# A new order inside one tile: Scalar's |h| ahead of the norms, the rounding of x a tile later

## The chip, the cores and the metric

The kernel runs on one core of a Trainium2 chip. The metric is the device time of one launch in microseconds (us), the median of several runs; the kernel before takes 1549.27 us (three runs, 1548.06 to 1551.54). Engines are named as in the profile: PE (TensorE, matmuls), PEld (its weight loads), DVE (VectorE), ACT (ScalarE), POOL (GpSimd) and SP (which here only issues DMAs).

## The reference

A linear state-space layer with a gated input, then a gated feed-forward network whose operands are all rounded to a 4-bit grid in blocks of 16; each is added to its input and normalised.

```python
u  = gelu(x @ W_u.T + b_u) * sigmoid(x @ W_g.T + b_g)
uB = u @ Bm.T
s_t = s_{t-1} @ A.T + uB_t ;  y_t = s_t @ Cm.T + D          # scan over 512 steps
x1 = layernorm(x + y)
def q(v):            # blocks of 16 along the last dimension
    scale = max(max(abs(v)) / 6, 1e-12)
    return GRID[searchsorted(MID, abs(v / scale))] * sign(v) * scale   # GRID 0,.5,1,1.5,2,3,4,6
h   = silu(q(x1) @ q(w_gate).T) * (q(x1) @ q(w_up).T)       # 256 -> 704
out = layernorm(x1 + q(h) @ q(w_down).T)                    # 704 -> 256
```

The input is 32 sequences of 512 tokens of 256 numbers.

## The kernel before, in words

The program has three blocks, one after the other. `scan_block` and `carry_block` (the first 470 us) prepare the weights and run the scan in chunks of 32 steps. `tile_block`, where the change lies, takes the 16384 tokens in 128 tiles of 128 tokens and runs the feed-forward network on them, while it also moves the scan's state on from step to step.

Every matmul is made exact enough by splitting one operand into a high and a low part: `xT_hi`/`xT_lo` for x, `hT_hi`/`hT_lo` for h, `S_hi`/`S_lo` for the state. So each product costs three matmuls.

`tile_block` is a software pipeline written out by hand. Each engine has a function `iteration(m, at)`, called once for each tile number N, and each works in that one pass on different tiles, named by their offset from N:

- `new` (N+4): PE makes y from the state (L1266, function `output`), DVE adds it to x (L1494), ACT squares for the first norm (L1360).
- `quant` (N+3): ACT applies the first norm (L1383, semaphore `x1_ready`), DVE takes the maximum of each block (L1470) and the reciprocal scales (L1474, L145, L1482), POOL scales x into `x_grid` (L1211), ACT writes its magnitude `x_mag` (L1433) into a half of PSUM bank NS, and DVE rounds it: up with a line of `round_up` (L135) and back into `x_q` (L1517, semaphore `x_grid_ready`).
- `rescaled` (N+2): POOL multiplies `x_q` by its unit (L1193).
- `nxt` (N+1): PE transposes `x_q` (L1240), ACT copies `xT_hi` (L1389), DVE makes `xT_lo` (L1467).
- `mid` (N): PE's gate and up products (L1248: 12 matmuls of 512 columns and 6 of 384), ACT's silu (L1420), DVE's product h and its block maximum (L1504, L1507), unit and reciprocal (L145, L1522).
- `prev` (N-1): DVE scales h (L1461), ACT takes |h| (L1399), DVE rounds it up and back (L135, L150), POOL multiplies by the unit (L1201, L1205).
- `old` (N-2): PE transposes h (L1240), ACT copies `hT_hi` (L1375 the last 256 columns, L1393 the first 512), PE subtracts it (L1320), ACT copies the rest `hT_lo` (L1408), PE does the down product (L1344, L1347).
- `late` (N-3) and `done` (N-4): residual sum (L1455) and second norm (L1402), then the store.

POOL's L1222 to L1228 make both norms' factors (`norm_ready`).

Each engine works strictly through its own list; the engines meet at semaphores. The state's group half is stepped by PE in every second tile (L1257, function `step`, called by `advance`): I call these *step tiles*, and the others, which hold the y product L1266 instead, *project tiles*. After two steps the new state of a group is split: ACT copies `S_hi` (L1380) and POOL subtracts to `S_lo` (L1188), in two of eight tiles. PE's step writes the other half of bank NS, the bank where `x_mag` lies, so it may only start when DVE has finished reading `x_mag`:

```python
need(pe, s_new_ready, 4 * sm + 2 * g + half)
need(pe, x_grid_ready, t.n - 1)              # t is new, so this counts tiles up to N+2
step(sm, g, half).then_inc(step_ready, 1)
```

Of the kernel before, what the change touches and what calls it, by code (L numbers as in the profile page):

```python
# [24 lines left out]
P = 128  # L25
# [910 lines left out]
def tile_block(nc, allocator, sem, bank, w_pair, r_even, ident, Dbc, A2_hi, A2_lo, CC_hi, CC_lo, x_tok,  # L936
               last_state, guT_hi, guT_lo, wdT_hi, wdT_lo, wd_tail, x_rows, out_rows):
    with ExitStack() as stack:
# [229 lines left out]
        def _(pool):  # L1168
# [6 lines left out]
            def iteration(m, at):  # L1175
# [8 lines left out]
                if new.live and new.closes is not None:  # L1184

                    sm, g = new.closes
                    pool.wait_ge(s_new_hi, 2 * sm + g + 1)
                    pool.tensor_tensor(S_lo[:, :, group_cols(g)], local(sm, g), S_hi[:, :, group_cols(g)].bitcast(F32),  # L1188
                                       ALU.subtract).then_inc(s_new_lo, 1)
# [164 lines left out]
        def _(act):  # L1354
# [8 lines left out]
            def iteration(m, at):  # L1363
# [5 lines left out]
                if quant.live or done.live:  # L1369
                    act.wait_ge(norm_ready, norms)  # L1370
# [6 lines left out]
                if new.live and new.closes is not None:  # L1377
                    sm, g = new.closes
                    act.wait_ge(s_new_ready, 4 * sm + 2 * g + 2)
                    act.activation(S_hi[:, :, group_cols(g)], local(sm, g), ACT.Copy).then_inc(s_new_hi, 1)  # L1380
                if quant.live:

                    act.activation(row(quant), row(quant), ACT.Identity,  # L1383
                                   bias=norm[:, before, 0, 1:2], scale=norm[:, before, 0, 0:1]).then_inc(x1_ready, 1)
# [6 lines left out]
                if old.live:  # L1391
                    act.wait_ge(turned_a, old.n + 1)
                    act.activation(hT_hi[:, 0:4, :], bank[:, HT_A, :].rearrange("p (c t) -> p c t", t=P),  # L1393
                                   ACT.Copy).then_inc(hT_hi_ready, 1)
                if prev.live:
                    act.wait_ge(h_scaled, prev.n + 1)

                    need(act, turned_a, prev.n)
                    act.activation(h_mag, h_of(prev), ACT.Abs, scale=ROUND).then_inc(h_mag_ready, 1)  # L1399
                if done.live:  # L1400

                    act.activation(row(done), row(done), ACT.Identity,  # L1402
                                   bias=norm[:, before, 1, 1:2], scale=norm[:, before, 1, 0:1]).then_inc(out_ready, 1)
# [37 lines left out]
        def _(dve):  # L1441
# [6 lines left out]
            def iteration(m, at):  # L1448

                new, quant, nxt, mid, prev, late = (Tile(m, at, n) for n in (AHEAD, AHEAD - 1, 1, 0, -1, -JOIN))  # L1450
# [12 lines left out]
                if quant.live:  # L1463
                    dve.wait_ge(x1_ready, quant.n + 1)
                if nxt.live:
                    dve.wait_ge(xT_hi_ready, nxt.n + 1)
                    dve.tensor_tensor(xT_lo[:, nxt.parity], bank[:, HT_B, XT_AT:512].rearrange("p (c t) -> p c t", t=P),  # L1467
                                      xT_hi[:, nxt.parity].bitcast(F32), ALU.subtract).then_inc(xT_lo_ready, 1)
                if quant.live:
# [7 lines left out]
                if prev.live:  # L1477
                    dve.wait_ge(h_mag_ready, prev.n + 1)
                    round_up(dve, h_of(prev), h_mag, h_rounded)
# [29 lines left out]
                if quant.live:  # L1509
                    dve.wait_ge(x_mag_ready, quant.n + 1)  # L1510
                    round_up(dve, x_grid, x_mag, x_rounded)
# [3 lines left out]
                if quant.live:  # L1515
                    dve.wait_ge(x_rounded, quant.n + 1)
                    dve.scalar_tensor_tensor(x_q[:, quant.parity, :], x_mag, STEP_MIN, x_grid, ALU.max, ALU.subtract,  # L1517
                                             reverse1=True).then_inc(x_grid_ready, 1)
# [33 lines left out]
```

## Time and profile before

| | before |
|---|---|
| median of three runs | 1549.27 us |
| the profiled execution, own time | 1550.26 us |
| its span, first to last instruction | 1548.4 us |
| busy: PE, PEld, DVE, ACT, POOL | 1501.2, 1317.9, 1211.1, 924.6, 685.1 us |
| granted TensorE clock, mean | 0.991 |
| tile stage | from about 471 us to the end |

Busy times are sums over the span. A matmul's row lasts longer than its share of PE, because matmuls overlap: the spacing of starts tells what PE delivers. In the tile stage the row PE of the 40 slices stands at 9 throughout, DVE at 9, ACT at 7 and POOL at 5 or 6.

### The profile page before, as it was taken

What the parts mean: (1) busy time and instruction counts of PE and PEld (TensorE: products, weight loads), DVE (VectorE), ACT (ScalarE), POOL (GpSimd) and SP (SyncE); (2) the same over time, 40 slices, a digit from 0 to 9 for tenths busy, and PEclk for the clock granted to TensorE, in tenths of its full rate; (3) what the DMA queues carried; (4) which work ended last, traced back from release to release, by engine and by line L of the source; (5) the groups of instructions that cost most, each with busy time, mean ns of one, the idle gap of its engine ahead of it and who ended that gap; (6) DMA issues with size and microseconds to landing.
All of it is one profiled execution on the core that took longest, in us unless ns stands there. A gap on an engine that the chain in (4) does not pass through costs nothing.

```text
span 1548.4 us, 29450 instructions
## 1 busy us (share of the span) xinstructions
PE 1501.2 (97%) x8754; PEld 1317.9 (85%) x8754; DVE 1211.1 (78%) x2785; ACT 924.6 (60%) x2094; POOL 685.1 (44%) x1176
## 2 busy tenths in 40 slices
PE   6999999999978999999999999999999999999997
PEld 5788888888866988988989989989988988989886
DVE  3555666665436998999999999999999999999885
ACT  3333333343424776776776776676777777777765
POOL 1001010110005566566556556555665665665663
PEclk9999999999998999999999999999999999999999
DMA  4011111111000000000000000000000000000000
GB/s 148 28 41 41 41 41 41 43 38 55 14 24 1 21 22 28 26 22 27 24 24 24 24 24 24 24 27 21 24 27 20 24 27 22 22 27 24 25 25 25
DMA packets 48928, 46.69 MB, mean 30 GB/s; under 512 B 4336, under 2 KB 48624, under 8 KB 48880
## 3 DMA queue, kind: packets, MB, share of 16 engines
q1 hardware_dynamic: 48192, 45.96, 9.6%
q8 instruction: 25, 0.41, 0.1%
q10 hardware_dynamic: 688, 0.13, 0.1%
q14 instruction: 23, 0.19, 0.0%
HBM read 29.30 MB, written 16.78 MB: 30 GB/s over the span
## 4 chain that ended last, share of the span: by engine, by line
DVE 28%; POOL 16%; issue 14%; ACT 7%; PE 4%; POOLq 0%; DVEq 0%; ACTq 0%; DMA 0%
DVE h_q L150 6%; POOL h_q L1205 5%; POOL x_grid L1211 4%; DVE xT_lo L1467 3%; DVE x_tok L1470 2%; POOL h_q L1201 2%; POOL x_tok L1226 2%; DVE x_grid L135 2%; DVE x_tok L135 2%; ACT bank L1433 2%; DVE x_first L1461 2%; DVE x_tok L1522 2%; DVE x_tok L1474 2%; PE bank L1248 2%; ACT r_even L1383 2%
## 5 line engine op out<-in xcount | busy, mean ns | idle before, releaser
L1248 PE MATMUL bank<-guT_hi,xT_hi 128*128 128x512 f32 (+1 forms) x768 | 299.5, 390 | 0.0
L1248 PE MATMUL bank<-guT_hi,xT_lo 128*128 128x512 f32 (+1 forms) x768 | 287.8, 375 | 0.0
L1248 PE MATMUL bank<-guT_lo,xT_hi 128*128 128x512 f32 (+1 forms) x768 | 286.6, 373 | 0.0
L1201 POOL TENSOR_TENSOR h_q<-h_q,x_tok 128x64 f32<-128x64 f32 x128 | 37.6, 294 | 368.1 <-DVE h_q L150 368.1
L1344 PE MATMUL bank<-wdT_hi,hT_hi 128*128 128x256 f32 x640 | 180.9, 283 | 2.1 <-ACT hT_lo L1408 2.0
L1205 POOL TENSOR_TENSOR h_q<-h_q,x_tok 128x704 f32<-128x704 f32 x128 | 178.4, 1393 | 10.0
L1344 PE MATMUL bank<-wdT_hi,hT_lo 128*128 128x256 f32 x640 | 181.1, 283 | 0.0
L1344 PE MATMUL bank<-wdT_lo,hT_hi 128*128 128x256 f32 x640 | 180.9, 283 | 0.0
L305 POOL TENSOR_TENSOR r_even<-x_tok,Dbc 128x1024 f32 x14 | 33.8, 2413 | 324.5 <-PE bank L340 324.5
L1248 PEld LDWEIGHTS bank<-guT_lo,xT_hi 128*128 128x128 f32 x768 | 145.4, 189 | 21.7
L1248 PEld LDWEIGHTS bank<-guT_hi,xT_lo 128*128 128x128 f32 x768 | 144.5, 188 | 22.1
L494 ACT ACTIVATE u<-bank,bias_u 128x512 f32<-128x512 f32 x64 | 44.2, 690 | 199.2 <-PE bank L320 199.2
L1248 PEld LDWEIGHTS bank<-guT_hi,xT_hi 128*128 128x128 f32 x768 | 145.2, 189 | 18.2
L594 DVE SCALAR_TENSOR_TENSOR u<-gate,u 128x512 f32<-128x512 f32 x64 | 46.5, 727 | 140.3 <-ACT gate L498 140.3
L1360 ACT ACTIVATE squares<-r_even,x_tok 128x256 bf16 (+1 forms) x248 | 128.3, 517 | 31.6 <-DVE r_even L1494 16.7
L1240 PE MATMUL bank<-ident,h_q 128*128 128x128 f32 x768 | 126.8, 275 | 4.4 <-POOL h_q L1205 4.1
L1375 ACT ACTIVATE hT_hi<-bank 128x256 fp32r<-128x256 f32 x128 | 49.4, 386 | 135.0 <-POOL x_tok L1228 129.3
L1408 ACT ACTIVATE hT_lo<-bank 128x256 fp32r<-128x256 f32 (+1 forms) x256 | 111.7, 491 | 30.6 <-PE bank L1320 30.6
L1344 PEld LDWEIGHTS bank<-wdT_hi,hT_hi 128*128 128x128 f32 x640 | 121.7, 190 | 3.4 <-ACT hT_lo L1408 3.4
L1344 PEld LDWEIGHTS bank<-wdT_hi,hT_lo 128*128 128x128 f32 x640 | 122.3, 191 | 0.0
L1344 PEld LDWEIGHTS bank<-wdT_lo,hT_hi 128*128 128x128 f32 x640 | 121.9, 190 | 0.0
L1433 ACT ACTIVATE bank<-x_grid 128x256 f32<-128x256 f32 x128 | 49.6, 388 | 114.2 <-POOL x_grid L1211 114.1
(207 smaller groups left out, 4410.4 us busy)
## 6 DMA issues: line engine op xcount, KB each, us to landing
out_dram<-r_even SPq DMA_DIRECT2D x124, 128.0 KB, 1.7
x_tok<-in_L_attn_x_dram SPq DMA_DIRECT2D x30, 512.0 KB, 3.6
r_even<-in_L_attn_x_dram SPq DMA_DIRECT2D x60, 128.0 KB, 2.1
r_even<-in_L_attn_x_dram SPq DMA_DIRECT2D x2, 512.0 KB, 5.6
w_all<-in_L_ffn_w_down_dram SPq DMA_DIRECT2D x1, 704.0 KB, 7.7
w_all<-in_L_ffn_w_gate_dram SPq DMA_DIRECT2D x1, 640.0 KB, 5.5
w_all<-in_L_ffn_w_up_dram SPq DMA_DIRECT2D x1, 640.0 KB, 6.6
x_first<-in_L_attn_x_dram SPq DMA_DIRECT2D x4, 128.0 KB, 2.1
```

What stands on the lines that cost most here:

```text
L135: dve.scalar_tensor_tensor(grid, mag, STEP_MIN, grid, ALU.max, ALU.add).then_inc(ready, 1)
L150: dve.scalar_tensor_tensor(mag, mag, STEP_MIN, grid, ALU.max, ALU.subtract, reverse1=True).then_inc(ready, 1)
L1201: pool.tensor_tensor(blocks16(h_q[:, INNER:KCH * P]), blocks16(h_mag[:, INNER - KLAST:INNER]), spread(h_unit[:, prev.parity, (INNER - KLAS ...
L1205: pool.tensor_tensor(blocks16(h_mag), blocks16(h_mag), spread(h_unit[:, prev.parity, :], P, INNER), ALU.mult).then_inc(h_q_ready, 1)
L1211: pool.tensor_tensor(blocks16(x_grid), blocks16(row(quant)), spread(x_inv, P, DIM), ALU.mult).then_inc(x_scaled, 1)
L1240: return pe.matmul(out, block, ident[:, :], start=first, stop=last, is_transpose=True)
L1248: mm = pe.matmul(flat[:, a:b], x[:, kh, :], w[:, kh, a:b], start=i == 0, stop=i == len(todo) - 1)
L1344: pe.matmul(bank[:, FFN, 0:DIM], a[:, c, :], w[:, c, :], start=c == 0 and i == 0, stop=False)
L1360: act.activation(squares[:, :], x, ACT.Square, bias=sums[:, now, which:which + 1], scale=-float(DIM), accum_out=var[:, now, which:which + ...
L1375: act.activation(hT_hi[:, 4:KCH, :], bank[:, HT_B, 0:2 * P].rearrange("p (c t) -> p c t", t=P), ACT.Copy).then_inc(hT_hi_ready, 1)
L1408: act.activation(part, bank[:, b, 0:part.shape[1]], ACT.Copy).then_inc(hT_lo_ready, 1)
L1433: act.activation(x_mag, x_grid, ACT.Abs, scale=ROUND).then_inc(x_mag_ready, 1)
```

## The change

The same instructions are issued in another order on three engines; PE's and SP's lists are the same. In ACT's pass |h| (now L1385) moves up, before the norm's factors are waited for; `xT_hi` (L1379) and the first piece of `hT_hi` (L1373) are ahead of that wait too; `S_hi` (L1399) comes after the first norm (L1394). In DVE's pass the rounding of x is that of `rescaled` (N+2) instead of `quant` (N+3): its round-up comes before `xT_lo`, its round-off (L1478, which signals `x_grid_ready`) after h's round-up and after the wait for `x1_ready`, and x's maximum (L1481) after that. POOL makes `S_lo` in the pass after the one in which the group closed. No wait in PE's code is changed.

```diff
 # POOL
-                if new.live and new.closes is not None:
-                    sm, g = new.closes
+                if quant.live and quant.closes is not None:
+                    sm, g = quant.closes
                     pool.wait_ge(s_new_hi, 2 * sm + g + 1)
                     pool.tensor_tensor(S_lo[:, :, group_cols(g)], ...
 # ACT: the pieces in their new order
+                if old.live:    # wait turned_b; hT_hi[:, 4:KCH]
+                if nxt.live:    # wait turned_b; xT_hi
+                if prev.live:   # wait h_scaled, turned_a; h_mag
                 if quant.live or done.live:
                     act.wait_ge(norm_ready, norms)
+                if old.live:    # wait turned_a; hT_hi[:, 0:4]
+                if quant.live:  # first norm -> x1_ready
                 if new.live and new.closes is not None:   # S_hi
 # DVE
-                new, quant, nxt, mid, prev, late = ...
+                new, quant, rescaled, nxt, mid, prev, old, late = ...
                 ...                                       # L1455 residual, L1461 h scaled
-                if quant.live:
-                    dve.wait_ge(x1_ready, quant.n + 1)
+                if rescaled.live:
+                    dve.wait_ge(x_mag_ready, rescaled.n + 1)
+                    round_up(dve, x_grid, x_mag, x_rounded)
                 if nxt.live:                              # xT_lo
+                if prev.live:
+                    dve.wait_ge(h_mag_ready, prev.n + 1)
+                    round_up(dve, h_of(prev), h_mag, h_rounded)
+                if quant.live:
+                    dve.wait_ge(x1_ready, quant.n + 1)
+                if rescaled.live:
+                    dve.wait_ge(x_rounded, rescaled.n + 1)
+                    dve.scalar_tensor_tensor(x_q[:, rescaled.parity, :], x_mag, STEP_MIN, x_grid, ALU.max,
+                                             ALU.subtract, reverse1=True).then_inc(x_grid_ready, 1)
                 if quant.live:                            # x's maximum, scales
...
-                if quant.live:                            # after h's maximum
-                    dve.wait_ge(x_mag_ready, quant.n + 1)
-                    round_up(dve, x_grid, x_mag, x_rounded)
...
-                if quant.live:                            # after h's unit
-                    dve.wait_ge(x_rounded, quant.n + 1)
-                    dve.scalar_tensor_tensor(x_q[:, quant.parity, :], ...
```

DVE, from the product h of a project tile into the next (step) tile. Before:

```order
L1504 TENSOR_TENSOR x_tok<-bank,x_tok 128x704
L1507 TENSOR_REDUCE x_tok<-x_tok 128x44
L135 SCALAR_TENSOR_TENSOR x_grid<-bank,x_grid 128x256
L145 TENSOR_SCALAR x_tok<-x_tok 128x44
L1517 SCALAR_TENSOR_TENSOR x_q<-bank,x_grid 128x256
L1522 RECIPROCAL x_tok<-x_tok 128x44
L1455 SCALAR_TENSOR_TENSOR x_first,x_tok<-bank,x_first 128x256
L1461 SCALAR_TENSOR_TENSOR x_tok<-x_tok 128x704
L1467 TENSOR_TENSOR xT_lo<-bank,xT_hi 128x256
L1470 TENSOR_REDUCE x_tok<-r_even 128x16
```

Now the same stretch (L1512 is the product h, L1462 the scaling, L1478 the round-off of x):

```order
L1512 TENSOR_TENSOR x_tok<-bank,x_tok 128x704
L1515 TENSOR_REDUCE x_tok<-x_tok 128x44
L145 TENSOR_SCALAR x_tok<-x_tok 128x44
L1523 RECIPROCAL x_tok<-x_tok 128x44
L1456 SCALAR_TENSOR_TENSOR x_first,x_tok<-bank,x_first 128x256
L1462 SCALAR_TENSOR_TENSOR x_tok<-x_tok 128x704
L135 SCALAR_TENSOR_TENSOR x_grid<-bank,x_grid 128x256
L1469 TENSOR_TENSOR xT_lo<-bank,xT_hi 128x256
L135 SCALAR_TENSOR_TENSOR x_tok<-h_q,x_tok 128x704
L1478 SCALAR_TENSOR_TENSOR x_q<-bank,x_grid 128x256
L1481 TENSOR_REDUCE x_tok<-r_even 128x16
```

The two roundings of x have moved from between h's maximum and reciprocal into the next pass, where the round-off stands behind h's round-up.

ACT, the start of a step tile's pass. Before (L1433 is `x_mag`, the last of the pass ahead):

```order
L1433 ACTIVATE bank<-x_grid 128x256
L1375 ACTIVATE hT_hi<-bank 128x256
L1383 ACTIVATE r_even<-r_even,x_tok 128x256
L1389 ACTIVATE xT_hi<-bank 128x256
L1393 ACTIVATE hT_hi<-bank 128x512
L1399 ACTIVATE h_q<-x_first 128x704
L1402 ACTIVATE r_even<-r_even,x_tok 128x256
L1408 ACTIVATE hT_lo<-bank 128x256
```

Now:

```order
L1433 ACTIVATE bank<-x_grid 128x256
L1373 ACTIVATE hT_hi<-bank 128x256
L1379 ACTIVATE xT_hi<-bank 128x256
L1385 ACTIVATE h_q<-x_first 128x704
L1390 ACTIVATE hT_hi<-bank 128x512
L1394 ACTIVATE r_even<-r_even,x_tok 128x256
L1402 ACTIVATE r_even<-r_even,x_tok 128x256
L1408 ACTIVATE hT_lo<-bank 128x256
```

|h| stands third instead of fifth, and the first norm (L1383, now L1394) stands behind |h| and the large piece of `hT_hi`.

POOL around the split of the state. Before, in a project tile's pass:

```order
L1228 TENSOR_TENSOR x_tok<-x_tok 128x4
L1182 TENSOR_TENSOR r_even<-r_even,Dbc 128x256
L1188 TENSOR_TENSOR S_lo<-w_pair,S_hi 128x2x256
L1193 TENSOR_TENSOR x_q<-x_q,x_tok 128x256
L1201 TENSOR_TENSOR h_q<-h_q,x_tok 128x64
```

Now, in the step tile's pass that follows it:

```order
L1228 TENSOR_TENSOR x_tok<-x_tok 128x4
L1188 TENSOR_TENSOR S_lo<-w_pair,S_hi 128x2x256
L1193 TENSOR_TENSOR x_q<-x_q,x_tok 128x256
L1201 TENSOR_TENSOR h_q<-h_q,x_tok 128x64
L1205 TENSOR_TENSOR h_q<-h_q,x_tok 128x704
```

`S_lo` has changed to the pass that holds no L1182.

## Rows read from the trace of the kernel before

**Rows 1.** Windows: us, busy time of each engine (instructions), granted clock, DMA.

```profile
600.00:1400.00 800.00, 796.63 (x4952) 719.28 (x4951) 726.79 (x1796) 570.57 (x1382) 481.56 (x849) 1.00 0.08 24
```

**Rows 2.** Waits from 600 to 1500 us: us in total, times, longest.

```profile
ACT hT_hi L1375 <- POOL x_tok L1228: 106.2, 109, 1.1
DVE x_grid L135 <- ACT bank L1433: 40.8, 93, 0.8
PEld bank L1320 <- ACT hT_hi L1393: 22.4, 54, 0.7
```

**Rows 3.** Timeline of PE, a step tile: start us, us, instruction.

```profile
1013.45 0.38 PE L1240 MATMUL bank<-ident,h_q 128*128 128x128 f32 x2
...
1017.07 0.28 PE L1257 MATMUL bank<-S_hi,A_hi 128*128 128x256 f32 x1
...
1021.23 0.38 PE L1240 MATMUL bank<-ident,h_q 128*128 128x128 f32 x2
```

**Rows 4.** Timeline of PE, first transposes of a project and the next tile.

```profile
510.45 0.38 PE L1240 MATMUL bank<-ident,h_q 128*128 128x128 f32 x2
...
518.89 0.38 PE L1240 MATMUL bank<-ident,h_q 128*128 128x128 f32 x2
```

**Rows 5.** Line L1257 from 503 to 1463.9 us: count, durations, first and last start.

```profile
L1257 PE MATMUL bank<-S_hi,A_hi x118: 277/280/283, 506.3 to 1462.9; 128*128 128x256 f32 x118
```

**Rows 6.** Timeline of a project tile in which PE waits.

```profile
1041.13 0.41 DVE L1467 TENSOR_TENSOR xT_lo<-bank,xT_hi 128x256 fp32r<-128x256 f32 x1
...
1041.69 0.59 PE L1320 MATMUL bank<-hT_hi,minus_ident 128*128 128x256 f32 x2 [0.30 <-DVE xT_lo L1467]
```

**Rows 7.** Timeline of DVE around the step tile of rows 3.

```profile
1011.68 0.89 DVE L1504 TENSOR_TENSOR x_first<-bank,x_first 128x704 f32<-128x704 f32 x1 [0.52 <-PE bank L1248]
...
1014.12 0.42 DVE L1517 SCALAR_TENSOR_TENSOR x_q<-bank,x_grid 128x256 f32<-128x256 f32 x1
...
1019.66 0.89 DVE L1504 TENSOR_TENSOR x_tok<-bank,x_tok 128x704 f32<-128x704 f32 x1 [0.21 <-ACT x_tok L1420]
```

**Rows 8.** Timeline of the last tiles, DVE, where no rounding of x stands between.

```profile
1509.42 0.91 DVE L1461 SCALAR_TENSOR_TENSOR x_first<-x_first,x_tok 128x704 f32<-128x704 f32 x1
...
1511.19 0.89 DVE L135 SCALAR_TENSOR_TENSOR x_first<-h_q,x_first 128x704 f32<-128x704 f32 x1 [0.53 <-ACT h_q L1399]
...
1513.08 0.89 DVE L1504 TENSOR_TENSOR x_tok<-bank,x_tok 128x704 f32<-128x704 f32 x1
...
1515.78 0.89 DVE L1461 SCALAR_TENSOR_TENSOR x_tok<-x_tok 128x704 f32<-128x704 f32 x1
```

**Rows 9.** Timeline of ACT, the step tile of rows 3 and the last tiles.

```profile
1015.64 0.60 ACT L1393 ACTIVATE hT_hi<-bank 128x512 fp32r<-128x512 f32 x1
1016.12 0.80 ACT L1399 ACTIVATE h_q<-x_first 128x704 f32<-128x704 f32 x1
...
1510.36 0.79 ACT L1399 ACTIVATE h_q<-x_first 128x704 f32<-128x704 f32 x1 [0.44 <-DVE x_first L1461]
1511.06 0.59 ACT L1402 ACTIVATE r_even<-r_even,x_tok 128x256 f32<-128x256 f32 x1
```

**Rows 10.** Timeline of the first tiles: round-off of x, the first norm, x's maximum.

```profile
470.15 0.42 DVE L1517 SCALAR_TENSOR_TENSOR x_q<-bank,x_grid 128x256 f32<-128x256 f32 x1
...
470.54 0.60 ACT L1383 ACTIVATE r_even<-r_even,x_tok 128x256 f32<-128x256 f32 x1 [0.88 <-POOL x_tok L1228]
...
471.18 0.42 DVE L1470 TENSOR_REDUCE x_tok<-r_even 128x16 f32<-128x256 f32 x1 [0.60 <-ACT r_even L1383]
```

**Rows 11.** Timeline of POOL beside DVE.

```profile
475.20 1.27 POOL L1188 TENSOR_TENSOR S_lo<-w_pair,S_hi 128x512 fp32r<-128x512 f32 x1 [0.74 <-ACT S_hi L1380]
...
1019.22 1.40 POOL L1205 TENSOR_TENSOR h_q<-h_q,x_tok 128x704 f32<-128x704 f32 x1
...
1039.71 0.74 POOL L1182 TENSOR_TENSOR r_even<-r_even,Dbc 128x256 f32 x1 [0.36 <-issue]
...
1040.04 1.17 DVE L1461 SCALAR_TENSOR_TENSOR x_tok<-x_tok 128x704 f32<-128x704 f32 x1
```

More of the change, by code:

```diff
@@ L1368, in iteration @@
                 before = prev.parity
-                if quant.live or done.live:
-                    act.wait_ge(norm_ready, norms)
                 if old.live:
@@ L1376, in iteration @@
                                    ACT.Copy).then_inc(hT_hi_ready, 1)
[L1377 to L1380, printed above, removed]
-                if quant.live:
-                    act.activation(row(quant), row(quant), ACT.Identity,
-                                   bias=norm[:, before, 0, 1:2], scale=norm[:, before, 0, 0:1]).then_inc(x1_ready, 1)
                 if nxt.live:
@@ L1390, in iteration @@
                                    ACT.Copy).then_inc(xT_hi_ready, 1)
+                if prev.live:
+                    act.wait_ge(h_scaled, prev.n + 1)
+                    need(act, turned_a, prev.n)
+                    act.activation(h_mag, h_of(prev), ACT.Abs, scale=ROUND).then_inc(h_mag_ready, 1)
+                if quant.live or done.live:
+                    act.wait_ge(norm_ready, norms)
                 if old.live:
@@ L1394, in iteration @@
                                    ACT.Copy).then_inc(hT_hi_ready, 1)
[L1395 to L1399, printed above, removed]
+                if quant.live:
+                    act.activation(row(quant), row(quant), ACT.Identity,
+                                   bias=norm[:, before, 0, 1:2], scale=norm[:, before, 0, 0:1]).then_inc(x1_ready, 1)
+                if new.live and new.closes is not None:
+                    sm, g = new.closes
+                    act.wait_ge(s_new_ready, 4 * sm + 2 * g + 2)
+                    act.activation(S_hi[:, :, group_cols(g)], local(sm, g), ACT.Copy).then_inc(s_new_hi, 1)
                 if done.live:
@@ L1448, in iteration @@
             def iteration(m, at):
-                new, quant, nxt, mid, prev, late = (Tile(m, at, n) for n in (AHEAD, AHEAD - 1, 1, 0, -1, -JOIN))
+                new, quant, rescaled, nxt, mid, prev, old, late = (Tile(m, at, n) for n in (
+                    AHEAD, AHEAD - 1, AHEAD - 2, 1, 0, -1, -BEHIND, -JOIN))
                 now = mid.parity
@@ L1476, in iteration @@
                     unit(dve, x_unit[:, quant.parity, :], x_amax, x_scales)
-                if prev.live:
-                    dve.wait_ge(h_mag_ready, prev.n + 1)
-                    round_up(dve, h_of(prev), h_mag, h_rounded)
                 if quant.live:
@@ L1514, in iteration @@
                     unit(dve, h_unit[:, mid.parity, :], h_amax, h_scales)
-                if quant.live:
-                    dve.wait_ge(x_rounded, quant.n + 1)
-                    dve.scalar_tensor_tensor(x_q[:, quant.parity, :], x_mag, STEP_MIN, x_grid, ALU.max, ALU.subtract,
-                                             reverse1=True).then_inc(x_grid_ready, 1)
                 if mid.live:
```

## The prediction

> **What bounds the kernel now.** I read the windows first. In 800 us of the tile stage PE is busy for 796.6, DVE for 726.8, ACT and POOL for much less, at the full granted clock [rows 1]. PE's busy time alone does not show that it is the bound, because matmuls overlap; so I read its timeline by tiles. A step tile lasts from its first transpose at 1013.45 to the next tile's at 1021.23, 7.78 us, and its step of the state (L1257) starts 3.62 us in [rows 3]. I found no wait of PE in the step tiles. A project tile lasts 8.44 us where PE does not wait, as from 510.45 to 518.89 [rows 4]. The stage's real pace comes from the step's own line: 118 starts are 59 steps, from 506.3 to 1462.9, so 58 pairs of tiles in 956.6 us, 16.49 us a pair [rows 5]. Against 7.78 + 8.44 = 16.22 that leaves 0.27 us a pair in which PE waits, all of it in project tiles at L1320. There it waits for `hT_hi` and `xT_lo`: `xT_lo` ends at 1041.54, the matmul starts at 1041.69 [rows 6], and the table of waits has 22.4 us for the weight load of this line [rows 2]. So the whole stage can give back at most 58 x 0.27 = 15.7 us, 1.0%. The much larger waits of ACT for the norm (106.2 us) and of DVE for `x_mag` (40.8 us) [rows 2] are waits of engines with room: they cost what they make L1320 late, no more.
>
> **The change, part by part.** ACT's |h|, `xT_hi` and the small piece of `hT_hi` no longer stand behind the wait for the norm, and DVE no longer stops for `x_mag` in mid-pass. This brings `xT_lo` and |h| forward. Take the project tile after the step tile of rows 3, with its start as zero. The product h (L1504) starts at 1019.66, at -1.57 [rows 7]. In the last tiles, where DVE already runs the list as it will be (product, maximum, unit, reciprocal, residual, scaling, with no rounding of x between), the scaling L1461 starts 2.70 us after the product (1513.08 to 1515.78) [rows 8], so at 1.13. |h| follows 0.94 after the scaling's start (1509.42 to 1510.36), the next ACT instruction 0.70 after that [rows 8, 9]: the large piece of `hT_hi` runs from 2.77 to 3.37 (0.60 long [rows 9]). With 0.15 to the matmul, as in rows 6, L1320 can start at 3.52; the twelve matmuls ahead of it are done at 3.62, as in the step tile. The wait there goes, with 0.10 us to spare: -0.27 us for each of 58 pairs, -15.7 us. Bounds: between that and nothing.
>
> What the change adds stands in code that it does not touch. PE's step waits until x's rounding of tile N+2 is finished, since it writes the bank that `x_mag` lies in. Before, that rounding belonged to the pass ahead: in rows 7 the round-off L1517 ends at 1014.54, 2.53 us ahead of the step at 1017.07. Now the round-off of tile N+2 stands in the same pass, behind h's round-up and behind the wait for the first norm. Its time in the step tile, counted from 1013.45: the product h starts at 1011.68, -1.77, released by PE's up product [rows 7]; the scaling 2.70 later, 0.93; |h| at 1.87; the large `hT_hi` at 2.57; the first norm 0.48 after it (the spacing behind L1393 in rows 9), 3.05, and 0.60 long [rows 10], so until 3.65. DVE goes on 0.04 later (471.14 to 471.18 [rows 10]), at 3.69. The other branch is no later: |h| ends at 2.66, h's round-up starts 0.04 later [rows 8, 9] and takes 0.89, until 3.59. The round-off takes 0.42 and ends at 4.11; with 0.15 to the matmul the step starts at 4.26 instead of 3.62. PE stands still for 0.64 us in each of 59 step tiles, and what is queued behind it (L1320, the rest of the up product, the down product, the next transposes) is all later by as much. Nothing makes this up: the chain starts at PE's own up product, so a slower PE moves its start too.
>
> `S_lo` (1.27 us [rows 11]) moves into the step tile in one pair of two, where before it had the project tile's slack. A row shows what can happen beside it: the scaling L1461 took 1.17 instead of 0.91 when POOL's L1182 had started 0.33 ahead [rows 8, 11]. If `S_lo` starts behind the scaling and is held until that ends at 1.84, it runs to 3.11; h's round-up wants to start at 2.70 and is held in its turn until 3.11, ends at 4.00, and the round-off starts 0.31 later than 3.69. Half the step tiles, so 0.15 on the mean. Bounds: 0, if they don't hold each other, and 0.63, if all of `S_lo` comes ahead of the scaling; I take 0.15, as the order of starts above gives.
>
> The Trainium skill, SBUF — State Buffer, section Who interferes with whom, says that a DVE instruction with two SBUF inputs and a GpSimd instruction that reads SBUF exclude each other, and that the later one fully blocks. The rows of L1461 and L1182 agree. By this rule the sum below stands; without it the term of 0.15 falls and the sum would be 59 x 0.64 - 15.7 = +22.1 us.
>
> Costed at nothing: `S_hi` behind the first norm (ACT still has its wait for PE's L1320 behind it), x's maximum and scales later in the pass, and POOL's product on `x_q`, which PE needs a tile later. POOL's product on h ends at 1020.62, 0.61 us ahead of the transpose that needs it [rows 3, 11]; that is its cover, and in a step tile PE's start slides by the stall as well. In the first tiles the round-off (470.15) comes behind the norm (until 471.14), some 1.0 us later [rows 10], in up to three tiles, while `xT_hi` comes earlier: 0, between -3 and +3.
>
> **The sum.** Against the profiled execution's own 1550.26 us: 59 x (0.64 + 0.15) = +46.6, and -15.7: +30.9, 1581.2 us. The median of the runs is 0.99 lower, which gives 1580 us, 2.0% slower.
>
> **The rivals.**
> *Faster.* PE's step is not held, because the round-off is done when PE gets there. DVE loses a wait of 40.8 us in 900, and if all its passes ran ahead of PE, the round-off could be early. The point is 3.62 - 0.15 = 3.47 for the end of the round-off, 0.64 us before my time for it. Against it: the chain hangs on PE's up product, and DVE waited for that too in rows 7 (0.52). Its price is the whole gain: 1549.3 - 15.7 = 1533.6 us.
> *Even.* The chain is shorter by some 0.3 to 0.4 us, say because |h| or the norm start earlier than the spacings of the last tiles say, and `S_lo` holds nobody; a stall of 0.27 cancels the gain: 1549 us.
> *Far slower.* `S_lo` gets in ahead of the scaling, or POOL's late returns (0.61 us of cover) reach PE's transposes as well. With 0.63 instead of 0.15: 59 x 1.27 - 15.7 = +59.2, 1608 us.
>
> **How the numbers follow.** The forecast, a stall of 0.45 to 0.95 us in the step tiles, has 0.72: between 59 x 0.45 - 15.7 = +10.9 and 59 x 0.95 - 15.7 = +40.4, with 3 us for the first tiles 1557 to 1593. Far slower has 0.15, faster 0.08, even 0.05. What a measurement of this kernel tells from no change is about 0.2%, 3 us. So faster 0.08, within 0.2% 0.05, slower 0.87. The range is 1556 to 1602 us: it leaves out the faster and the even case and the upper end of the far slower one.
>
> **What would show it.** In the changed kernel's timeline of PE the start of L1257 behind the first transpose is read: 4.26 (and some 4.6 where POOL makes `S_lo`) instead of 3.62, and the waits have a line of PE or PEld at L1257 released by DVE's round-off of x, some 40 us in all. L1320 in project tiles at 3.62 and its wait gone shows the gain. In DVE's timeline the round-off follows ACT's first norm. If L1257 starts at 3.62, the forecast is wrong at its main step; if it is late but released by something else, or the project tiles are longer than 8.44, a size or a cover was wrong.

## The result, and the profile after

The changed kernel takes 1591.84 us (median of six runs, 1586.56 to 1594.41) beside 1550.28 us for the kernel before (six runs): 1.026 times as long by the means of the runs, interval 1.0238 to 1.0285. The profiled execution is the shortest of the six, 1586.56 us with a span of 1584.8; against the 1550.26 us of the profiled execution before that is +36.3 us, while the medians lie 41.6 us apart.

The page of the changed kernel, busy time by engine, and the shares of the chain that ended last (before, DVE led it with 28% ahead of POOL's 16%):

```profile
PE 1502.4 (95%) x8754; PEld 1313.0 (83%) x8754; DVE 1257.7 (79%) x2785; ACT 937.6 (59%) x2094; POOL 724.9 (46%) x1176
...
PE 34%; DVE 22%; issue 8%; ACT 7%; POOL 1%; DVEq 0%; ACTq 0%; POOLq 0%
```

The window of [rows 1] in the changed kernel: PE loses 24 us of busy time in 800, DVE gains 7.

```profile
600.00:1400.00 800.00, 772.69 (x4772) 692.25 (x4771) 733.47 (x1732) 561.22 (x1335) 497.01 (x818) 1.00 0.07 23
```

The waits that answer to [rows 2] (engine, its line, what it waited for: us in total, times, longest; `issue` is idle time for which the profile names no releaser). ACT's wait for the norm and DVE's for `x_mag` are gone. L1320 waits 5.7 us instead of 22.4. New are the lines of L1257, with PEld and PE in the same places; its line view over the whole stage answers to [rows 5].

```profile
PEld bank L1257 <- issue: 50.8, 53, 1.2
PE bank L1257 <- DVE x_q L1478: 30.0, 53, 0.8
DVE x_tok L135 <- ACT h_q L1385: 11.4, 53, 0.3
DVE x_first L135 <- ACT h_q L1385: 10.4, 53, 0.2
PEld bank L1320 <- ACT hT_hi L1390: 5.7, 12, 0.5
...
L1257 PE MATMUL bank<-S_hi,A_hi x120: 278/283/357, 506.8 to 1508.4; 128*128 128x256 f32 x120
```

A step tile of the changed kernel without `S_lo` (timeline of all engines: start us, us, instruction, in brackets the idle time before it), which answers to [rows 3]. The tile starts at 1033.55 and the next at 1042.12, 8.57 us later instead of 7.78:

```profile
1031.89 0.89 DVE L1512 TENSOR_TENSOR x_first<-bank,x_first 128x704 f32<-128x704 f32 x1 [0.30 <-PE bank L1248]
...
1033.55 0.38 PE L1240 MATMUL bank<-ident,h_q 128*128 128x128 f32 x2
...
1034.59 0.89 DVE L1462 SCALAR_TENSOR_TENSOR x_first<-x_first,x_tok 128x704 f32<-128x704 f32 x1
...
1035.51 0.80 ACT L1385 ACTIVATE h_q<-x_first 128x704 f32<-128x704 f32 x1 [0.66 <-DVE x_first L1462]
1035.73 0.42 DVE L1469 TENSOR_TENSOR xT_lo<-bank,xT_hi 128x256 fp32r<-128x256 f32 x1
1036.21 0.58 ACT L1390 ACTIVATE hT_hi<-bank 128x512 fp32r<-128x512 f32 x1
1036.34 0.89 DVE L135 SCALAR_TENSOR_TENSOR x_first<-h_q,x_first 128x704 f32<-128x704 f32 x1 [0.19 <-ACT h_q L1385]
1036.68 0.59 ACT L1394 ACTIVATE r_even<-r_even,x_tok  x1
...
1037.31 0.42 DVE L1478 SCALAR_TENSOR_TENSOR x_q<-bank,x_grid 128x256 f32<-128x256 f32 x1
...
1037.81 0.62 POOL L1193 TENSOR_TENSOR x_q<-x_q,x_tok 128x256 f32<-128x256 f32 x1 [2.28 <-DVE x_q L1478]
...
1037.88 0.36 PE L1257 MATMUL bank<-S_hi,A_hi 128*128 128x256 f32 x1 [0.55 <-DVE x_q L1478]
...
1038.10 0.37 DVE L1485 TENSOR_SCALAR x_tok<-x_tok 128x16 f32<-128x16 f32 x1
...
1038.67 0.52 PE L1320 MATMUL bank<-hT_hi,minus_ident 128*128 128x256 f32 x2
```

The step starts 4.33 us into the tile instead of 3.62. From the first of its six matmuls to L1320 it then takes 0.79 us (1037.88 to 1038.67), 0.71 in [rows 3]'s kind of tile (3.62 to 4.33): after a wait PE comes back 0.08 us late.

To set the parts against each other I took the length of every tile, from its first transpose to the next tile's, in 58 pairs from 500 us on, of four kernels (the two named by their labels come in the next section):

| mean, us | before | after | e10 | e1 |
|---|---|---|---|---|
| step tile | 7.79 | 8.63 | 8.08 | 7.78 |
| L1257 starts in it at | 3.62 | 4.40 | 3.63 | 3.62 |
| project tile | 8.70 | 8.51 | 8.64 | 8.51 |
| pair | 16.49 | 17.14 | 16.71 | 16.29 |

Before to after: +0.84 in the step tile and -0.20 in the project tile, 58 x 0.65 = 37.5 us. That is the whole growth of the span (36.4): the first of these tiles starts 1.7 us earlier (500.96 instead of 502.67), and what lies behind the last pair takes 0.6 us longer.

### The profile page after: what moved, and what is told of

Its sections match the earlier page's. It is cut to its first block, busy times and chain, and to the rows that moved or that the text cites. A ratio compares the mean times of both kernels' runs of the same rounds, so it can differ in the third digit from the quotient of the medians.

```text
span 1584.8 us, 29565 instructions
## 1 busy us (share of the span) xinstructions
PE 1502.4 (95%) x8754; PEld 1313.0 (83%) x8754; DVE 1257.7 (79%) x2785; ACT 937.6 (59%) x2094; POOL 724.9 (46%) x1176
## 4 chain that ended last, share of the span: by engine, by line
PE 34%; DVE 22%; issue 8%; ACT 7%; POOL 1%; DVEq 0%; ACTq 0%; POOLq 0%
PE bank L1248 15%; PE bank L1344 5%; DVE x_tok L1515 5%; PE bank L1266 5%; PE bank L1257 4%; DVE x_first L1512 3%; DVE x_first L1462 3%; PE bank L1240 3%; PE bank L1320 2%; DVE x_q L1478 2%; ACT hT_hi L1390 2%; ACT h_q L1385 2%; DVE r_even L1456 2%; ACT r_even L1394 1%; DVE x_tok L1512 1%
## 5 line engine op out<-in xcount | busy, mean ns | idle before, releaser
L1193 POOL TENSOR_TENSOR x_q<-x_q,x_tok 128x256 f32<-128x256 f32 x128 | 80.5, 629 | 224.0 <-DVE x_q L1478 224.0
L1433 ACT ACTIVATE bank<-x_grid 128x256 f32<-128x256 f32 x128 | 49.7, 388 | 98.0 <-POOL x_grid L1211 97.9
```

Of the source, the lines that this page charges most:

```text
L1193: pool.tensor_tensor(blocks16(x_q[:, rescaled.parity, :]), blocks16(x_q[:, rescaled.parity, :]), spread(x_unit[:, rescaled.parity, :], P, ...
L1433: act.activation(x_mag, x_grid, ACT.Abs, scale=ROUND).then_inc(x_mag_ready, 1)
```

## Experiments

Three theories stood at first. A: PE's wait at L1257 is the price; the round-off of x stands too late in the pass in which PE's step needs its bank. B: DVE and POOL hold each other in the new order, and DVE's longer busy time is the price. C: ACT's first norm comes late and holds DVE. After the first four runs B and C were drawn together into D: DVE's own row of instructions, with its gaps and what holds it, fills the pair of tiles, and PE's wait is only where that shows. Ratios are to the kernel before on the same chip, with 95% intervals.

**e1: the round-off ahead of h's round-up.** x's round-off moves from behind the wait for `x1` to right behind `xT_lo`; the wait for `x1` stays, on a small added instruction on one column.

```diff
                 if nxt.live:                              # xT_lo
+                if rescaled.live:
+                    dve.wait_ge(x_rounded, rescaled.n + 1)
+                    dve.scalar_tensor_tensor(x_q[:, rescaled.parity, :], x_mag, STEP_MIN, x_grid, ...)
                 if prev.live:                             # h's round-up
                 if quant.live:
                     dve.wait_ge(x1_ready, quant.n + 1)
-                if rescaled.live:                         # x's round-off
+                    dve.tensor_scalar(mark, eps[:, 0:1], 1.0, None, ALU.mult)
```

> The changed kernel with one move: DVE's round-off of x (it signals x_grid_ready) stands right behind xT_lo, ahead of h's round-up and of the wait for the first norm; that wait is carried by a new one-column instruction, some 0.1 us a tile. Theory A (PE's step of the state waits for this round-off, nothing else matters): the round-off ends some 2.9 us behind the tile's first transpose, L1257 starts at 3.62 in step tiles, step tiles last 7.78 and project tiles 8.44 but for one in four; about 0.993 of the kernel before, 1538 to 1542 us. Theory B (DVE and POOL hold each other up; DVE's busy time rose by 47 us and that sets the pace): the long instructions and their clashes are still there, 1.02 to 1.03. Theory C (Scalar's late first norm is what everything waits for): unchanged, 1.026.

Measured: 1535.17 us, 0.990 [0.9887, 0.9920], a little under A's 1538 to 1542. It beats both kernels. Its window of [rows 1], and a step tile in its timeline (its lines are one higher on PE):

```profile
600.00:1400.00 800.00, 799.66 (x5014) 730.89 (x5013) 745.08 (x1915) 587.95 (x1402) 580.72 (x861) 1.00 0.08 25
```

```profile
912.35 0.38 PE L1241 MATMUL bank<-ident,h_q 128*128 128x128 f32 x2
...
914.76 0.41 DVE L1474 SCALAR_TENSOR_TENSOR x_q<-bank,x_grid 128x256 f32<-128x256 f32 x1
915.09 0.88 DVE L135 SCALAR_TENSOR_TENSOR x_first<-h_q,x_first 128x704 f32<-128x704 f32 x1
...
915.97 0.28 PE L1258 MATMUL bank<-S_hi,A_hi 128*128 128x256 f32 x1
...
920.13 0.38 PE L1241 MATMUL bank<-ident,h_q 128*128 128x128 f32 x2
```

The tile has its 7.78 us again and the step starts 3.62 in. Two things changed at once, though: PE waits no longer, and the gap before h's round-up (0.19 in the timeline after) is filled. A alone would explain it, D as well.

**e2: PE's wait taken away by another place for `x_mag`.** `x_mag` goes to the free half of the down product's bank. PE's wait for the round-off passes from the step to the down product, later in the tile. Two waits are added: ACT writes `x_mag` after the down product, and DVE's first instruction of a pass (L1457 here), which reads that bank, waits for `x_mag`.

```diff
-        x_mag = bank[:, NS, DIM:2 * DIM]
+        x_mag = bank[:, FFN, DIM:2 * DIM]
-                need(pe, x_grid_ready, t.n - 1)
+                        dve.wait_ge(x_mag_ready, rescaled.n + 1)   # ahead of the residual on late
```

> The changed kernel with all lists of DVE, ACT and POOL in their new order, but x_mag lies in the free half of the down product's PSUM bank: PE's step of the state has no wait for the rounding of x any more, the down product (over 1.5 us later in the tile) has it instead, ACT's write of x_mag waits for the down product before, DVE's residual sum for that write. Theory A: L1257 at 3.62, step tiles 7.78, about 0.993 of before, 1538 to 1544 us. Theories B and C: DVE's list, its clashes with POOL and the late norm are as they were, so 1.02 to 1.03.

Measured: 1586.61 us, 1.024 [1.0221, 1.0256], as slow as the change although PE's step waits for nothing. Two of its DVE waits (the others are the same for the other buffer and 4.0 us of issue), and PEld's at L1319:

```profile
DVE x_tok L135 <- ACT h_q L1386: 11.3, 53, 0.3
...
DVE r_even L1457 <- ACT bank L1432: 6.9, 36, 0.2
...
PEld bank L1319 <- ACT hT_hi L1391: 21.6, 53, 1.2
```

DVE waits for PE nowhere: its own row is the bound, and my wait lies in it. From the start of the reciprocal ahead of L1457 to L1457 it takes 1.13 us a pair here and 0.76 in the changed kernel. So e2 tells nothing against A; it tells that DVE's row is close behind.

**e10: the same, with the added wait where it can be afforded.** As e2, but ACT takes `x_mag` in the next pass, between `xT_hi` and |h|, after the instruction that reads the bank; DVE's first instruction waits for nothing new.

```diff
+                if rescaled.live:                          # ACT, ahead of |h|
+                    if late.live:
+                        act.wait_ge(r2_ready, late.n + 1)
+                    act.wait_ge(x_scaled, rescaled.n + 1)
+                    act.activation(x_mag, x_grid, ACT.Abs, scale=ROUND).then_inc(x_mag_ready, 1)
```

> The changed kernel, but x's magnitude stands in the free half of the down product's bank, taken by ScalarE in the next pass between xT_hi and |h|, behind the instruction that reads that bank; TensorE's step then waits for no round-off, and VectorE has no new wait in front of its first instruction (as it had in e2_mag_elsewhere, where that wait took 0.47 us of a pair). VectorE's order is untouched. Theory A (TensorE's wait is the price): ratio to before 0.993 to 1.005. Theory D (VectorE's row fills the pair): 1.012 to 1.024, as in e2_mag_elsewhere.

Measured: 1562.5 us, 1.007 [1.0051, 1.0085], between the two expected ranges. Taking PE's wait away without touching DVE's order brings back 1.026 - 1.007 = 1.9% of the 2.6%. What is left is DVE's row, which hardly waits for PE any more (2.6 us in 900). It reaches PE through POOL: in the step tiles of e10 POOL's product on h ends 0.13 us ahead of the transposes that need it (0.69 in the changed kernel), and the weight load of these transposes is idle for 12.0 us in all, 43 times.

```profile
DVE x_tok L135 <- ACT h_q L1391: 11.7, 55, 0.3
DVE x_first L135 <- ACT h_q L1391: 10.5, 54, 0.2
DVE x_first L1511 <- PE bank L1248: 2.6, 12, 0.5
```

**e9: DVE's gap filled, but PE held.** e1, with PE's step waiting for the one-column instruction behind h's round-up.

```diff
                 need(pe, x_grid_ready, t.n - 1)
+                need(pe, marked, t.n)
-                    dve.tensor_scalar(mark, eps[:, 0:1], 1.0, None, ALU.mult)
+                    dve.tensor_scalar(mark, eps[:, 0:1], 1.0, None, ALU.mult).then_inc(marked, 1)
```

> The kernel of e1_off_early (x's round-off ahead of h's round-up, x1's wait on a one-column instruction), but TensorE's step now waits for that one-column instruction behind h's round-up, so it is held about as late as in the changed kernel, while VectorE's gap before h's round-up stays filled. Theory A (TensorE's wait at the step is the price): the wait of 0.4 to 0.6 us in a step tile is back, 59 x 0.4 to 0.6 = 24 to 35 us above e1_off_early, ratio to before 1.006 to 1.014. Theory D (VectorE's own row of instructions is what fills the pair of tiles; it grew by the gap of 0.28 us before h's round-up and by the instructions held beside GpSimd, and TensorE's wait is only where that shows): VectorE's row is short, so the wait costs next to nothing, ratio 0.990 to 1.000.

Measured: 1574.73 us, 1.015 [1.0129, 1.0169]: a little above A's range and far from D's. The wait, put into a kernel that had none, costs 2.5%, but not all of that is PE standing still. PE is held for less than meant: L1259 (the step here) starts 3.93 us in on the mean, 0.31 late, and the step tile is 8.18 us long, 0.40 more than in e1. The project tiles, which hold no step, grow by 0.24 (8.75 instead of 8.51): the whole order has slid against POOL, the scaling of h (L1465) is held by POOL's sum of x and D (L1184), and L1323 waits for what follows from it.

```profile
936.43 0.74 POOL L1184 TENSOR_TENSOR r_even<-r_even,Dbc 128x256 f32 x1
936.45 1.46 DVE L1465 SCALAR_TENSOR_TENSOR x_tok<-x_tok 128x704 f32<-128x704 f32 x1
...
939.28 0.61 PE L1323 MATMUL bank<-hT_hi,minus_ident 128*128 128x256 f32 x2 [0.17 <-ACT hT_hi L1393]
```

**e8: e1 without the added instruction.** The round-back of h (L150) moves ahead of x's maximum and carries the wait for `x1`.

```diff
-                    dve.tensor_scalar(mark, eps[:, 0:1], 1.0, None, ALU.mult)
+                if prev.live:
+                    dve.wait_ge(h_rounded, prev.n + 1)
+                    round_back(dve, h_of(prev), h_mag, h_grid_ready)
                 if quant.live:                            # x's maximum, scales
```

> As e1_off_early, but without the one-column instruction: the round-back of h is moved ahead of x's maximum and carries the wait for x1. Both theories: VectorE's row is 0.16 us a tile shorter than in e1_off_early, where TensorE is busy for 799.66 of 800 us; a shorter row then buys nothing, ratio 0.988 to 0.992. If VectorE still bounds e1_off_early in some tiles, 59 x up to 0.3 = up to 18 us less, down to 0.979.

Measured: 1552.64 us, 1.000 [0.9994, 1.0013], a miss for both theories: one instruction less, 17 us more than e1. The timeline shows why. POOL's product on `x_q` runs beside whatever follows h's round-up. In e1 that is x's maximum and the small scales, and nothing is held; here it is L150, 1.12 us instead of 0.83:

```profile
952.72 1.20 POOL L1194 TENSOR_TENSOR x_q<-x_q,x_tok 128x256 f32<-128x256 f32 x1 [1.02 <-DVE x_q L1474]
953.55 1.12 DVE L150 SCALAR_TENSOR_TENSOR h_q<-h_q,x_first 128x704 f32<-128x704 f32 x1
```

So B's mechanism is real: the product that stands beside L150 holds it for 0.3 us in every tile (1.13 instead of 0.83 on the mean), and the pair of tiles takes 16.52 us instead of 16.29, as DVE's idle time ahead of the product h takes up part of it.

**e6: a larger dose of the late norm.** The changed kernel with the wait for `x1` ahead of h's round-up.

```diff
+                if quant.live:
+                    dve.wait_ge(x1_ready, quant.n + 1)
                 if prev.live:                             # h's round-up
-                if quant.live:
-                    dve.wait_ge(x1_ready, quant.n + 1)
```

> The changed kernel with the wait for the first norm ahead of h's round-up instead of ahead of x's round-off, so that both come later: the round-off ends some 0.8 us later. Theory A: L1257 at some 5.1 instead of 4.37, 59 x 0.75 = 44 us more, and up to 17 us more if POOL's product of h then comes late for PE's transposes: 1635 to 1655 us, 1.054 to 1.067. Theory B: the same instructions clash no more than before, about 1.03.

Measured: 1678.27 us, 1.083 [1.0807, 1.0843], more than expected. The wait stands in both tiles of a pair and not only where PE's step hangs on it: from 600 to 1500 us DVE waits ahead of h's round-up for 57.2 us in step tiles and 57.0 in project tiles, and the project tiles take 8.96 us instead of 8.51. One step tile:

```profile
994.52 0.89 DVE L135 SCALAR_TENSOR_TENSOR x_first<-h_q,x_first 128x704 f32<-128x704 f32 x1 [1.17 <-ACT r_even L1394]
...
995.89 0.36 PE L1257 MATMUL bank<-S_hi,A_hi 128*128 128x256 f32 x1 [1.41 <-DVE x_q L1478]
```

**e4 and e11: `S_lo`.** e4 is the changed kernel with `S_lo` back in the pass of the project tile; e11 is the kernel before with only `S_lo` moved a tile later.

```diff
-                if quant.live and quant.closes is not None:
-                    sm, g = quant.closes
+                if new.live and new.closes is not None:
+                    sm, g = new.closes
```

> The changed kernel with S_lo back in the pass in which the group closes (project tiles). Theory A with my 0.15 for it: the start of L1257 in the tiles that had S_lo comes from 4.40 to some 4.3, 3 to 9 us less, 1.020 to 1.024. Theory B, with S_lo as the main clash: 1.01 or less.

> The kernel before with only S_lo moved a tile later. Theory A, as the prediction priced it (0.15 us of VectorE held in each step tile on the path): 59 x 0.15 = 8.9 us, ratio 1.003 to 1.008. Theory D: in the kernel before VectorE waits 1.2 us in a pair for others, so a held instruction there is covered, and S_lo leaves the project tile's queue of GpSimd: ratio 0.994 to 1.001.

Measured: e4 1612.86 us, 1.041 [1.0375, 1.0435], slower than the change and a miss; e11 1556.89 us, 1.004 [1.0024, 1.0053]. That lies in A's range, but not by the prediction's route: L1257 stands at 3.62 in e11, in its tiles with `S_lo` too. There `S_lo` starts ahead of the scaling and holds it (1.48 to 1.53 instead of 0.91), so that POOL's product on h ends 0.13 us ahead of PE's transposes, and these wait. A step tile with `S_lo` takes 7.93 us, one without 7.79. From 600 to 1400 us, in e11:

```profile
PEld bank L1240 <- issue: 4.4, 23, 0.2
```

e4 and e11 are no contradiction. In the changed kernel `S_hi` comes late in ACT's pass, and in e4 POOL stands at `S_lo` for it, with `x_q` and h's product behind it in its queue, until PE's transposes wait:

```profile
951.60 0.62 ACT L1399 ACTIVATE S_hi<-w_pair 128x512 fp32r x1
...
952.39 1.29 POOL L1188 TENSOR_TENSOR S_lo<-w_pair,S_hi 128x512 fp32r<-128x512 f32 x1 [1.90 <-ACT S_hi L1399]
952.51 1.20 DVE L1485 TENSOR_SCALAR x_tok<-x_tok 128x16 f32<-128x16 f32 x1
...
957.00 0.33 PE L1240 MATMUL bank<-ident,h_q 128*128 128x128 f32 x1 [0.54 <-POOL h_q L1205]
```

Moving `S_lo` costs 0.4% by itself, and saves 1.4% once ACT's order has made `S_hi` late.

**e7, e12, e13, e14: the other parts alone.** e7 is the kernel before with only ACT's new order; e12 the kernel before with only x's part; e13 that with the late `S_lo` as well (the change without ACT's part); e14 is e1 without ACT's part. The edits are whole blocks of the change's diff, put in or taken back (ACT's in e7, e13 and e14, DVE's in e12), so no diff is shown.

> The kernel before with only ScalarE's part of the change: |h| ahead of the norms, S_hi behind them. Theory A (only TensorE's step wait on x's round-off costs; there is none here in the same pass): close to before, ratio 1.000 to 1.020. Theory D (VectorE's row fills the pair, so what it waits for ahead of its work counts): VectorE takes x's maximum directly behind xT_lo and must now wait for x1 behind |h|, two ScalarE instructions and a norm, 1 to 1.6 us in each of 118 tiles, of which 0.6 us a tile was waited for elsewhere before: ratio 1.03 to 1.08.

> The kernel before with only x's part: x rounded a tile later around the round-up of h, its maximum amid h's roundings, ScalarE's order and S_lo as before. |h| is ScalarE's fifth instruction there and ends 3.5 us into a tile, so h's round-up, and x's round-off behind it, end about 4.8 us in. Theory A: TensorE's step waits 1.2 us instead of 0.62, and the project tiles keep their 0.27 us: 59 x 1.3 = 77 us, ratio 1.04 to 1.06. Theory D: VectorE waits about 0.9 us for |h| in both tiles of a pair (0.28 us in the changed kernel): ratio 1.05 to 1.09.

> The changed kernel with only ScalarE's order put back. Both theories: as e12_x_alone and S_lo's price of e11_slo_alone (0.4%) on top, as S_hi is early here: ratio 0.002 to 0.006 above e12_x_alone. If a late S_lo were what makes the order work by itself, it would lie below e12_x_alone, as the changed kernel (1.026) lies below e4_slo_back (1.041).

> The kernel of e1_off_early with only ScalarE's order put back to that of before. TensorE's step waits for nothing new. Theory A: then ScalarE's order matters little, ratio 0.990 to 1.005. Theory D: VectorE waits 0.6 to 0.9 us in both tiles for |h|, against 0.5 us of slack that it has in a pair of e1_off_early: ratio 1.01 to 1.05; ScalarE's part of the change is then what e1_off_early needs.

Measured: e7 1801.04 us, 1.161 [1.1586, 1.1631]; e12 1746.94, 1.126 [1.1244, 1.1282]; e13 1743.8, 1.124 [1.1223, 1.1261]; e14 1694.55, 1.092 [1.0901, 1.0938]. e7, e12 and e14 are far above both ranges, on D's side. e13 was expected 0.002 to 0.006 above e12 and is as fast as e12, within the intervals. In e7 I had overlooked that the kernel before waits for `x1` ahead of `xT_lo`, so that PE's L1320 hangs on the late norm too; so e7 does not separate A from D. In e14 ACT's whole pass stands behind the norm, and DVE waits for `xT_hi` and for |h|, 1.35 us in a tile. One row each of e7 and e14:

```profile
1014.83 0.42 DVE L1467 TENSOR_TENSOR xT_lo<-bank,xT_hi 128x256 fp32r<-128x256 f32 x1 [2.00 <-ACT r_even L1394]
```

```profile
1007.56 0.42 DVE L1470 TENSOR_TENSOR xT_lo<-bank,xT_hi 128x256 fp32r<-128x256 f32 x1 [0.94 <-ACT xT_hi L1390]
```

So neither ACT's part nor x's can be had by itself, and e1 shows that the two together need one more instruction moved. Whether e1 needs `S_lo`'s new place was not run.

**What follows for the theories.** e10 and e9 against the change and e1 make a square. PE held, gap open: 1.026 (the change). PE free, gap open: 1.007 (e10). PE held, gap filled: 1.015 (e9). PE free, gap filled: 0.990 (e1). PE's wait is worth 1.9% or 2.5%, DVE's row 1.1% or 1.6%. The square is not a clean one: PE is held 0.77 us in the change and 0.31 in e9, and of e9's 0.65 us a pair over e1 0.24 lie in the project tiles. That A has the larger part rests on e10; that D is needed for the rest is shown by e1 and e10 together. What DVE's row is made of I worked out from its timeline, start to next start, means of 44 or 48 pairs from 650 us on (us a pair):

| DVE, from ... to the next instruction | before | after | e10 | e1 |
|---|---|---|---|---|
| maximum of h (before: and the wait for `x_mag`) | 2.56 | 1.84 | 1.84 | 1.84 |
| unit and reciprocal of h, units of x | 1.19 | 1.64 | 1.62 | 1.60 |
| scaling of h | 1.94 | 1.62 | 1.61 | 1.61 |
| `xT_lo` (after: and the wait for abs h) | 0.67 | 1.24 | 1.24 | 0.66 |
| round-up of h | 1.62 | 2.02 | 2.02 | 1.85 |
| first scale of x (beside POOL's `x_q`) | 0.41 | 0.57 | 0.58 | 0.17 |
| residual and state, with waits for PE and SiLU | 1.54 | 1.67 | 1.23 | 1.79 |
| everything else | 6.56 | 6.50 | 6.49 | 6.77 |
| pair | 16.49 | 17.10 | 16.63 | 16.29 |

The change took out of the row 0.72 of waiting for `x_mag` and 0.32 behind the scaling's start (0.09 of it POOL's hold on the scaling, most of the rest `xT_lo` waiting for `xT_hi`), and put back 0.45 (small instructions of h that now stand one behind the other), 0.57 (the wait for abs h, with nothing between), 0.40 (the round-up held by `S_lo`, and the round-off waiting for the norm) and 0.16. e1 takes out the second and the last, and part of the third.

## Why the prediction was right and where it was wrong

Forecast were 1580 us, measured 1591.84. The sum was made against the profiled execution: +30.9 there, against +36.3 measured. The other 5.3 us, by which the median of the changed kernel lies above its profiled execution, are in no trace and stay open.

*The main step held, almost row by row.* In the tile shown the product starts at -1.66 (predicted -1.77), and the links behind it are those of the sum: 2.70 to the scaling, 0.92 to |h| (0.94), 0.70 to the large `hT_hi` (0.70), 0.47 to the first norm (0.48), 0.04 from its end to DVE, 0.15 from the round-off's end to PE. L1257 starts at 4.33, predicted 4.26; the table of waits has its line released by DVE's round-off, 36 us over the stage, some 40 predicted. Over all step tiles L1257 is 0.77 late, and the sum had 0.64 + 0.15 = 0.79. That these two meet so closely is in part luck, as the next term shows.

*The term of `S_lo` had the right mechanism and the wrong size, and the agreement of the total hides it.* A step tile with `S_lo`, in the timeline:

```profile
1016.46 0.38 PE L1240 MATMUL bank<-ident,h_q 128*128 128x128 f32 x2
...
1018.34 1.30 POOL L1188 TENSOR_TENSOR S_lo<-w_pair,S_hi 128x512 fp32r<-128x512 f32 x1
...
1019.19 1.20 DVE L135 SCALAR_TENSOR_TENSOR x_first<-h_q,x_first 128x704 f32<-128x704 f32 x1 [0.20 <-ACT h_q L1385]
...
1020.87 0.35 PE L1257 MATMUL bank<-S_hi,A_hi 128*128 128x256 f32 x1 [0.63 <-DVE x_q L1478]
```

`S_lo` starts behind the scaling, 1.88 in (predicted 1.84), and h's round-up takes 1.20 instead of 0.89: held 0.31, where the prediction had 0.41 (from 2.70 to 3.11), of which 0.31 were to reach the round-off. Less than that arrives: L1257 stands at 4.41. From 650 us on the step tiles with `S_lo` have it at 4.37 to 4.42, those without at 4.23 to 4.26 or 4.33 to 4.34 in turn (one at 4.58): about 0.1 apart, 0.05 on the mean instead of 0.15. In the tile without `S_lo` shown above it is the norm that ends last (at 3.72, h's round-up at 3.68), so part of the hold falls where the round-off would have waited anyway. The stall itself is 0.67 there instead of 0.64. What fills the sum are the first tiles: L1257 at 5.82 in the first of them and 4.50 to 4.74 in the next five, 0.05 on the mean over all. The prediction had put the first tiles at 0, between -3 and +3; this is 2.8 us, and why they are late was not followed up. By the Trainium skill, SBUF — State Buffer, section Who interferes with whom, the held instruction would wait for the other's end; here the round-up ends 0.75 us after `S_lo` (1020.39 and 1019.64), less than its own 0.89, so by the recorded ends the hold (0.31) is shorter than the overlap (0.45), and the measured hold counts.

*The credit of -15.7 us was too large.* L1320 was to start at 3.52 behind matmuls that end at 3.62, with 0.10 to spare. In three project tiles of four that is so. In the fourth, where the loop turns, DVE's pass starts 1.17 into the tile instead of some 0.87, 0.20 of it idle for "issue", which is more than the 0.10; L1320 comes at 3.85 and the tile takes 8.77 us:

```profile
990.77 0.38 PE L1240 MATMUL bank<-ident,h_q 128*128 128x128 f32 x2
...
991.94 0.42 DVE L1456 SCALAR_TENSOR_TENSOR r_even<-bank,r_even 128x256 f32 x1 [0.20 <-issue]
...
994.62 0.61 PE L1320 MATMUL bank<-hT_hi,minus_ident 128*128 128x256 f32 x2
```

The kernel runs eight tiles in one turn of its loop, and this wait comes every eighth tile. A sign of it stood in [rows 11], where POOL's L1182 had been idle for 0.36 with the same word; I read that row for its duration only. The mean is -0.20 a pair instead of -0.27: 11.4 us instead of 15.7.

*A term was missing.* PE's return after the wait, 0.07 to 0.08 in each step tile, 59 x 0.07 = 4 us.

*"Nothing makes this up" held, but "its price is the whole gain" did not.* The faster rival put a kernel whose step isn't held at 1533.6 us. e10 frees PE's step, though by another place for `x_mag` and not by an early round-off, and takes 1562.5 us: with PE free the bound is DVE's row. The prediction had called DVE an engine with room; but its row, of which some 0.5 us a pair is waiting in e10, nearly fills the pair, and the change had lengthened it where I costed the edits at nothing (the wait for |h| with nothing between, small instructions one behind the other, x's scale beside POOL's product). e1, which frees PE and shortens the row, takes 1535.17 us (its profiled execution 1539.59), the rival's time within 2 us; its step tiles are at the rival's 7.78, its project tiles at 8.51 instead of 8.44.

## What to carry to other kernels

When a step is moved within a pass, look for every wait on it, on all engines and with its offset in tiles: a wait that had a pass to spare in the old order can become the tightest one in the new order, in code that the change does not touch. Before calling a stall the whole price, lay out the row of the engine that releases it, start to start: if that row nearly fills the period, taking the stall away buys only the difference, and the edit that pays is the one that shortens both. Among orders that are equally legal, put the instruction that nothing holds beside the other engine's product, and something independent into the gap of a round trip.

## What the runs showed of the hardware that I had not expected

A chain of short dependent instructions on DVE costs more than their sum in a mixed order. The unit and reciprocal of h and the units of x took 1.19 us a pair in the kernel before, with roundings between them, and 1.60 to 1.64 in the others (table above). In the tile shown above the independent `xT_lo` starts 0.08 us before the recorded end of the instruction ahead of it, whereas the unit of h, which waits for the maximum ahead of it, starts 0.03 behind that one's end (1033.71 to 1033.74). The Trainium skill, VectorE: DVE Perf Modes, section The DRAIN you can't avoid, measured a row of instructions in which a semaphore between them cost nothing; here the difference is 0.11 us, and the trace decides.

An instruction with one input can be held as well: x's first scale (L1485, 128x16) took 0.37 us beside POOL's L1193 in the tile shown, and 1.20 beside `S_lo` in e4, against 0.17 in e1. The Trainium skill, SBUF — State Buffer, section Who interferes with whom, counts `tensor_scalar` among the operations that can take the shared pair of ports; the rows agree.

PE's clock can fall behind a long stall. In the tile of e12 shown here the step waits 2.14 us, and in the stretch behind it the mean granted clock is 0.61 (1.2 GHz for a part of it, against 2.4), with matmuls of 0.42 instead of 0.28 us. From the step to the end of the tile 30 of e12's 58 step tiles take 5.7 us instead of 4.2, 45 us in all, of a growth of 194. The other 28, with waits of up to 2.5 us, take 4.2, and behind the one wait of 2.03 us in the changed kernel (its first step tile) the clock stayed at 1.00: what decides is open. Over the whole run the granted clock is 0.978, 0.963 and 0.961 in e7, e12 and e13 against 0.994 in the changed kernel; that is part of why they came out so far above what was expected.

```profile
923.24 0.36 PE L1257 MATMUL bank<-S_hi,A_hi 128*128 128x256 f32 x1 [2.14 <-DVE x_q L1478]
...
926.73 0.42 PE L1344 MATMUL bank<-wdT_lo,hT_hi 128*128 128x256 f32 x1
...
928.16 0.28 PE L1344 MATMUL bank<-wdT_lo,hT_hi 128*128 128x256 f32 x1
```

```profile
923.30:927.00 3.70, 3.70 (x17) 3.61 (x18) 2.41 (x9) 2.34 (x6) 2.40 (x4) 0.61 0.10 35
927.60:929.00 1.40, 1.40 (x14) 1.40 (x14) 1.30 (x4) 0.24 (x1) 1.24 (x5) 1.00 0.00 0
```
